# Rotary products on GpSimd and ternary steps in lumps, in the first batch of a two-layer attention and FFN kernel

**Profile.** The page is one execution under the profiler, slowest core; times in us unless marked ns, Lnnn a source line. Parts: engine busy times, 40 slices in busy tenths (PEclk is TensorE's granted clock), DMA queues, the critical chain, the costliest instruction groups (busy, mean ns, idle before and its releaser), DMA issues.

```text
span 831.3 us, 13246 instructions
## 1 busy us (share of the span) xinstructions
PE 772.2 (93%) x4608; PEld 477.0 (57%) x4608; DVE 621.5 (75%) x1674; ACT 473.9 (57%) x962; POOL 250.7 (30%) x225
## 2 busy tenths in 40 slices
PE   4867858989999999999999999999999999999996
PEld 2554536846436667865545667765545667774543
DVE  6989795867958678687967677788876667778862
ACT  3796756152795765133696766233586766233483
POOL 1001312042005886101103888100202988200201
PEclk9989888999999999999999999999999999999998
DMA  9131003058002220028101320018201310008300
GB/s 300 53 91 45 1 0 105 4 155 227 2 2 58 72 64 14 1 79 244 36 2 39 84 65 20 1 76 240 42 2 32 85 33 1 2 29 246 82 3 26
DMA packets 56819, 55.37 MB, mean 67 GB/s; under 512 B 14256, under 2 KB 43312, under 8 KB 56752
## 3 DMA queue, kind: packets, MB, share of 16 engines
q1 hardware_dynamic: 52768, 49.63, 21.0%
q10 hardware_dynamic: 3664, 3.84, 1.7%
q0 software_dynamic: 320, 1.05, 0.4%
HBM read 39.00 MB, written 15.24 MB: 65 GB/s over the span
## 4 chain that ended last, share of the span: by engine, by line
PE 68%; DVE 15%; issue 8%; ACT 5%; DMA 1%; POOL 1%; SPq 0%; ACTq 0%; POOLq 0%; DVEq 0%
PE bank L930 14%; PE bank L1041 6%; PE bank L965 6%; PE bank L1248 5%; PE bank L1232 5%; PE bank L1027 5%; PE bank L1143 5%; PE bank L1171 4%; PE bank L1215 3%; PE bank L1008 3%; PE bank L976 2%; PE bank L1220 2%; PE bank L990 2%; DVE region L1424 1%; PE bank L1163 1%
## 5 line engine op out<-in xcount | busy, mean ns | idle before, releaser
L1609 DVE TENSOR_REDUCE mx<-bank 128x1 f32<-128x512 f32 x256 | 161.2, 684 | 27.8 <-PE bank L1171 22.9
L930 PE MATMUL bank<-xnT,wrope 128*128 128x512 f32 x320 | 147.1, 602 | 2.9 <-DVE th L1447 1.5
L880 ACT ACTIVATE region<-bank 128x512 f32<-128x512 f32 x256 | 132.9, 602 | 25.5 <-PE bank L1220 24.2
L765 ACT ACTIVATE region<-region,nb 128x128 f32<-128x128 f32 x256 | 81.5, 390 | 73.9 <-DVE nb L1436 73.7
L606 POOL TENSOR_TENSOR region<-region 128x512 f32<-128x512 f32 x60 | 76.5, 1274 | 146.8 <-DVE region L1424 143.3
L930 PEld LDWEIGHTS bank<-xnT,wrope 128*128 128x128 f32 x320 | 58.6, 194 | 65.1 <-issue 60.9
L1417 DVE TENSOR_TENSOR region<-bank,cos_sb 128x512 f32<-128x512 f32 x80 | 54.3, 686 | 33.3 <-PE bank L930 33.0
L965 PE MATMUL bank<-region 128*128 128x128 f32 x512 | 75.9, 294 | 3.6 <-DVE region L1430 2.0
L746 ACT ACTIVATE region<-bank 64x512 f32<-64x512 f32 x80 | 47.5, 594 | 48.8 <-DVE region L1417 39.5
L965 PEld LDWEIGHTS bank<-region 128*128 128x128 f32 x512 | 65.4, 200 | 16.3 <-issue 11.1
L635 POOL TENSOR_TENSOR region<-region,bo_bc 128x256 f32<-128x256 f32 x16 | 11.6, 727 | 204.2 <-DVE region L1485 204.2
(11 more groups left out here) (144 smaller groups left out, 1366.7 us busy)
## 6 DMA issues: line engine op xcount, KB each, us to landing
wrope<-in_wrope SPq DMA_DIRECT2D x80, 128.0 KB, 2.2
scratch<-region SPq DMA_DIRECT2D x16, 512.0 KB, 4.9
Qp<-scratch SPq DMA_DIRECT2D x56, 128.0 KB, 3.5
Kp<-scratch SPq DMA_DIRECT2D x56, 128.0 KB, 3.8
scratch<-region SPq DMA_DIRECT2D x16, 256.0 KB, 5.4
X<-in_x SPq DMA_DIRECT2D x4, 512.0 KB, 4.1
out<-X SPq DMA_DIRECT2D x16, 128.0 KB, 2.0
VW<-v_rows SPq DMA_DIRECT2D x16, 102.0 KB, 2.8
```

Of the source, the lines that this page charges most:

```text
L765: nc.scalar.activation(Sm[:, u % 2, i, :], Sm[:, u % 2, i, :], ACT.Exp, bias=nb0[:, u % 2, i:i + 1], scale=-1.0)\
L880: nc.scalar.activation(P1[:, n % 8, :], turned_bank(n)[:, :], ACT.Exp, scale=SCALE1)\
L930: mm = nc.tensor.matmul(misc(b, name)[:, 0:width], lhs(c), xnT[:, c, :], start=(c == 0), stop=(c == DC - 1))
L1609: nc.vector.tensor_reduce(mx1[:, g % 2, column:column + 1], scores_bank(m)[:, :], AX.X, ALU.max)\
```

**Starting point.**

- median of three runs: 833.31 us
- profiled execution: 833.09 us, its span 831.3 us
- TensorE busy over the span: 772.2 us (93%)
- VectorE busy: 621.5 us (75%)
- ScalarE busy: 473.9 us (57%)
- GpSimd busy: 250.7 us (30%)

**Reference program.**

```python
def apply_rope(x, cos, sin):
    xr, xi = x[..., 0::2], x[..., 1::2]
    return stack([xr * c - xi * s, xr * s + xi * c])

def ternary_quant(w_fp32, g=64):
    w = w_fp32.astype(bfloat16); w_g = w.reshape(-1, g)
    scale = clip(mean(abs(w_g), -1), 1e-08)
    q = clip(round(w_g / scale), -1, 1)
    return w + stop_gradient((q * scale).reshape(w.shape) - w)

xn = layernorm(x)
q, k = apply_rope(xn @ wq), apply_rope(xn @ wk)          # 16 and 4 heads of 128
s = softmax(q @ k.T / sqrt(128) + window_mask) @ (xn @ wv) @ wo
gate, up = split(xn @ ternary_quant(w_gate_up).T)
g = silu(rms_norm(silu(gate) * up) @ ternary_quant(w_proj).T)
x = x + s * g                                            # then layer 1, alike
```

**Modification.** In the first batch, GpSimd does the sine product and the sum of rotations 5 to 19, and VectorE those of 0 to 4 only. The 30 ternary steps of pieces 1 to 5, dealt two or three to a unit before, stand in two lumps a piece: the scale and two steps in units 0, 3, 5, 8 and 10, the last three steps a unit later; they come after the gate and up operations of a unit instead of before them. On ScalarE the copies of turned weights (units 2, 7 and 12) and of turned outputs (unit 15) come before the copy of the turned probabilities instead of after it.

```diff
-TERN_STEPS = (2, 2, 2, 2, 2, 3, 3, 2, 2, 2, 3, 3, 2, 0, 0, 0)
-def ternary_at(s):
-    first = sum(TERN_STEPS[:s])
-    return [(1 + k // 6, k % 6) for k in range(first, first + TERN_STEPS[s])]
+TERN_FIRST = {0: 1, 3: 2, 5: 3, 8: 4, 10: 5}
+TERN_SECOND = {1: 1, 4: 2, 6: 3, 9: 4, 11: 5}
@@ GpSimd
-                    for r in rope_at(s) if b else ():
+                    for r in rope_at(s):
                         rotate(b, r)
@@ ScalarE
+                        for k in range(2) if b == 0 and s in TURN_UNITS else ():
+                            turned_weights(2 * TURN_UNITS.index(s) + k)
+                    if s == OT_UNIT:
+                        turned_outputs(b, 0)
                     if b == 0 and s:
                         first_blocks(b, s - 1)
-                    for k in range(2) if b == 0 and s in TURN_UNITS else ():
-                        turned_weights(2 * TURN_UNITS.index(s) + k)
-                    if s == OT_UNIT:
-                        turned_outputs(b, 0)
@@ VectorE
-                    for n, step in ternary_at(s) if b == 0 and s < NKV * TT else ():
-                        if step == 0:
-                            scales(n)
-                        else:
-                            quantise(n, step - 1)
-                    for r in rope_at(s) if b == 0 and s < NKV * TT else ():
-                        times_sin(0, r)
-                        rotary_sum(r)
                     for kind, i in ffn_at(b, s) if s < NKV * TT else ():
                         (gate if kind == "gate" else times_up)(b, i)
+                    if b == 0 and s in TERN_FIRST:
+                        scales(TERN_FIRST[s])
+                        for k in range(2):
+                            quantise(TERN_FIRST[s], k)
+                    if b == 0 and s in TERN_SECOND:
+                        for k in range(2, 5):
+                            quantise(TERN_SECOND[s], k)
```

More of the change, by code:

```diff
@@ L1428, in rotary_sum @@
                 dve.wait_ge(sin_done.sem, r + 1)
-                dst = rotated(r // 5, r % 5)
-                nc.vector.tensor_tensor(dst, dst, tiles(sw[:, r % 2, :], r % 5), ALU.add).then_inc(rope_done.sem, 1)
+                dst = rotated(0, r)
+                nc.vector.tensor_tensor(dst, dst, tiles(sw[:, r % 2, :], r), ALU.add).then_inc(rope_done.sem, 1)
             def mask_and_max(b, u):
```

**Effect.** Slower: a run takes 1.3% more time than it did.

The changed kernel takes 844.21 us (median of 4 runs, 843.04 to 846.29) against 833.2 us for the kernel before beside it: ratio 1.0134, interval 1.0115 to 1.0152. It is 11 us slower; 822 us were forecast.

A forecast was written before the change was run, and what follows sets the result against it. The prediction took VectorE's chain to bound the first batch's sixteen units. 20.7 us saved, less 5 for lumps and 5 for stretching, gave about 11 us: 833.3 - 11 = 822 us, range 814 to 829.

The forecast's parts named there:

- The step that failed: First batch: units with the scale and two ternary steps outlast TensorE, empty units fall to TensorE's pace; 5 us lost.
- 20.7 us leave VectorE, and 11 of them arrive: First batch: 15 sine products and 15 sums leave VectorE, 20.7 us; after two losses of 5 us about 11 us net.
- busy almost without a gap until 120 us: First batch's sixteen units, from 28 us: VectorE carries the chain almost without a gap until about 120 us.
- bf16 steps stretch beside GpSimd, at 5 us: First batch: VectorE's bf16 steps stretch while GpSimd works, some 8 of 25 steps at 0.6 us; 5 us lost.
- Transposes of the weights that no longer wait: Three pairs of weight transposes: pieces end one unit earlier, removing most of TensorE's 10.4 us idle; not added to the saving.
- a clock that may keep up: TensorE: three fewer idle stretches may also keep its clock up; no size given.
- The other side named: First batch: GpSimd's 2.6 us rotations hold ScalarE's swaps, lumps collide, three key groups start about 8 us late; 836 us; slower 0.07.
- What ends later in the phase ends the kernel later: After the first batch: everything behind the phase hangs on its end, so the gain of about 11 us should reach the finish.

**Why the prediction was wrong.**

It forecast 822 us, a gain of 11; the kernel took 844.2 us, a loss of 11. The main cause is the place of the ternary steps on VectorE, behind the gate. Putting the same steps back ahead of gate and product, with all else of the change kept, gave 832.2 us, 12 us less. Moving them behind the gate without new work on GpSimd gave 847.4 us against 833.9. Two or three steps to a unit behind the gate, with no lumps, gave 844.4 us where the same steps ahead of it gave 831.3. With GpSimd's part of the rotations cut to one column the two places gave 835.2 us (with lumps) and 825.0 us (spread).

One way through the runs adds the loss up: moving the rotations to GpSimd alone takes 833.9 to 831.3 us, the lumps and the new order on ScalarE to 832.2, and the place of the steps to 844.2.

All waits and sums below are of 28 to 160 us, which holds the sixteen units of the first batch in every kernel.

1. *The step that failed: a unit taken as a sum of VectorE's work.* The prediction said that a unit with a lump "still has about 7 us on VectorE while TensorE needs 5 to 6", and put 5 us on it. It looked at how much stands in a unit and not at the order, so the place behind the gate, which is in the diff, had no term at all. The runs put some 0.8 us on the lumps together with ScalarE's new order, and 12 us on the place. A unit is a ring of two engines: mask on VectorE, then exponentials, swaps and tanh on ScalarE, then the gate on VectorE, then the next mask. In unit 4 of the changed kernel, ScalarE took some 4.4 us from the first exponential to the end of tanh (61.35 to 65.70). Work ahead of the gate is hidden in them; behind it, it is added between gate and next mask. The wait for tanh rose from 1.3 to 17.8 us and ScalarE's wait for masks from 28.7 to 39.9 us. From its first mask to the next unit's, unit 4 took 11.0 us instead of 8.2. How much of the 12 us comes by way of TensorE's clock is not parted: its busy time rose from 772.2 to 779.0 us for the same matmuls, and was 773.2 us with the steps put back.
2. *20.7 us leave VectorE, and 11 of them arrive: right in the first half, wrong in the second.* The operations did go. But VectorE's busy time fell by 4.3 us only, and the move by itself made the kernel 2.6 us faster (831.3 us). The prediction also took VectorE to be busy almost without a gap until 120 us. The kernel before shows gaps: VectorE was busy 7.5 us of the 10 from 50 us on and 7.3 of the 10 from 80 us on.
3. *bf16 steps stretch beside GpSimd, at 5 us: the mechanism was right and its size too small.* The steps grew from 27.8 to 39.4 us, and the 128x16 scale operations from 0.9 + 0.9 to 1.9 + 2.8 us: 14.5 us. The scale operations' part is not all of the moved rotations: with the steps behind the gate and no rotation on GpSimd they took 4.7 us as well, beside GpSimd's sums of squares. With GpSimd's two operations cut to one column the kernel took 9 us less in the changed order and 6.3 us less in the old one. The estimate took 8 steps of 25 at 0.6 us, 5 us; the rows give 11.6 us over all steps. The means of two short ones rose from 0.72 and 0.85 us to 1.29 and 1.32 us. In the Trainium skill, GPSIMD Engine Reference, section 1 Specifications, VectorE contends with GpSimd in instructions with two inputs in SBUF or in a 2-port mode. By that rule, the trace agrees: the steps have two such inputs and grew, while the gate, which reads one input from a PSUM bank (`bank` in the rows, which TensorE writes) and only the other from SBUF, stayed at 688 ns (680 before), and the masks at 282 (284). One gate ran at 65.80 us for 0.69 us, wholly beside a sum of GpSimd (65.27 us, for 1.27 us).
4. *Transposes of the weights that no longer wait, because the pieces end one unit earlier, and a clock that may keep up: not in the changed kernel.* TensorE waited 10.4 us for the pieces before, and still 7.2 us in the changed kernel, with 1.9 us more for the gate there. It runs about a unit ahead of VectorE: it stood at the transposes of unit 7 while VectorE was in unit 6 (80.57 to 90.25 us), at the end of which the piece was ready, at 90.32 us. This too hangs on the place: with the same lumps ahead of the gate the wait was 2.2 us, as the prediction wanted, but the kernel took 832.2 us, so the shorter wait was worth nothing that shows. The mean granted clock of the span fell, from 0.979 to 0.971.
5. *The other side named, GpSimd holding ScalarE's swaps, with 836 us: not what happened.* The time did go to that side, but in the changed kernel no swap waited for GpSimd in the table of waits, and TensorE waited for it once, 1.4 us.
6. *What ends later in the phase ends the kernel later: right.* The mark behind the units came 9.99 us later, and the 681 us behind it were the same, 664.51 us of TensorE against 664.48. In the other direction it held in the main: with the steps ahead of the gate and GpSimd's part cut to one column the mark came 11.9 us earlier and the span was 10.2 us shorter.

What stays open: with GpSimd's part cut to one column, and in the good order, the move gave 825.0 us, 8.5 of 20.7 us. VectorE then waited 19.2 us for TensorE's scores and rotary products and for tanh, against 10.9 us in the kernel before, so much of what it saved went into waiting for the other two engines. Which of them sets the pace there was not tested.

**What to carry to other kernels.**

Where two engines hand one chain back and forth, as here, filler work belongs in front of the operation that waits for the other engine, not behind it: the same steps in the wrong place cost 10 to 13.5 us of 833 in four pairs of runs (two of which differ in the lumps too), more than moving 20.7 us of work to an idle engine gave (2.6 us). Before moving work from VectorE to GpSimd, look at what VectorE runs meanwhile: with bf16 operations that read and write only SBUF there, taking 20.7 us of work away lowered its busy time by only 4.3 us. And before placing work on VectorE, look at what the operation ahead of it releases on GpSimd.

**What the hardware showed that was not expected.**

Tiny operations are stretched too. The second scale operation of 128x16 elements took 174 ns in the mean before and 557 ns in the changed kernel: 1.29 and 0.96 us in two cases of five, 0.17 to 0.18 us in the others. Timeline of the changed kernel, the first unit:

```profile
34.87 1.27 POOL L598 TENSOR_TENSOR region<-region 128x512 f32<-128x512 f32 x1
34.88 1.29 DVE L1315 TENSOR_SCALAR H<-H 128x16 f32<-128x16 bf16 x1
```

Both end within 0.03 us of each other: the small operation lasts as long as GpSimd's. The same showed with no rotation on GpSimd, where only the ternary steps had moved behind the gate: this operation took 1.14 us and ended 0.03 us after GpSimd's sum of squares. In the Trainium skill, SBUF — State Buffer, section SBUF: two separate sides, the port pair that the two engines share is held for a whole instruction while the other blocks. By that rule, the trace agrees with 1.29 us beside 1.27. The scale operation has one input in SBUF, and whether it ran in a 2-port mode the profile does not show. GpSimd pays too: its sine product rose from a mean of 1302 ns in the second batch of the kernel before to 1516 ns in the first of the changed one, with one at 2.28 us, where a ternary step had begun 0.09 us ahead of it (66.41 and 66.50 us).
